# A recurrence kernel: six groups of preparation products issued one piece per step

### What is the reference?

```python
xz = layernorm(h) @ in_w                     # 192 -> 2 x 384
x_ssm, z = xz[..., :384], xz[..., 384:]
xc = silu(causal_conv(x_ssm, conv_w) + conv_b)
p  = xc @ xproj_w                            # B (64), C (64), dt (1)
dt = softplus(p[..., -1:] + dt_bias)
# per time step: h = exp(A*dt) * h + dt * B * xc ;  y = C . h   (384 channels x 64 states)
y  = (y + D * xc) * silu(z) @ out_w
```

### Which lines change?

In TensorE's `prepare` alone, some groups of products that were issued in one step are issued in two, in the same order and with the same semaphores at the last piece. Three input projections (two products each) and two of the four gate products (two halves each) have their second product one step later; B's 12 products are issued as 6 and 6; softplus's second pair of products becomes one and one, the last in the step that had been left free. The consumers on ScalarE and VectorE keep their steps.

```diff
-                elif s in (47, 50, 53):
-                    m = (s - 47) // 3
-                    after(pe, n1.T, b, KT)
-                    after(pe, conv, b, (TAPS - 1) * m)
-                    for k in range(KT):
-                        mm = pe.matmul(psP[:], in_w_sb[:, k, m * P:(m + 1) * P], xnT[:, k, :], start=(k == 0), stop=(k == KT - 1))
-                    mm.then_inc(x_mm.sem, 1)
-                elif s in (56, 59, 90, 93):
-                    c = {56: 0, 59: 1, 90: 2, 93: 3}[s]
+                elif s in (47, 48, 50, 51, 53, 54):
+                    m, k = divmod(s - 47, 3)
+                    if k == 0:
+                        after(pe, n1.T, b, KT)
+                        after(pe, conv, b, (TAPS - 1) * m)
+                    mm = pe.matmul(psP[:], in_w_sb[:, k, m * P:(m + 1) * P], xnT[:, k, :], start=(k == 0), stop=(k == KT - 1))
+                    if k == KT - 1:
+                        mm.then_inc(x_mm.sem, 1)
+                elif s in (56, 59, 60, 90, 93, 94):
+                    c, halves = {56: (0, (0, 1)), 59: (1, (0,)), 60: (1, (1,)), 90: (2, (0, 1)), 93: (3, (0,)), 94: (3, (1,))}[s]
...
-                    else:
+                    elif halves == (0,):
                         after(pe, z_gate, b, c)
-                    for k in range(KT):
+                    for k in halves:
                         mm = pe.matmul(psP[:, 0:DI], xnT[:, k, c * P:(c + 1) * P], in_w_sb[:, k, DI:2 * DI],
                                        start=(k == 0), stop=(k == KT - 1))
-                    mm.then_inc(z_mm.sem, 1)
+                    if k == KT - 1:
+                        mm.then_inc(z_mm.sem, 1)
...
-                elif s == 69:
-                    after(pe, c_copied, b, 1)
-                    for c in range(TC):
+                elif s in (69, 70):
+                    if s == 69:
+                        after(pe, c_copied, b, 1)
+                    for c in (2 * (s - 69), 2 * (s - 69) + 1):
                         for m in range(M3):
                             mm = pe.matmul(psP[:, c * NS:(c + 1) * NS], xc[:, m, c * P:(c + 1) * P], xproj_b[:, m, :],
                                            start=(m == 0), stop=(m == M3 - 1))
-                    mm.then_inc(b_mm.sem, 1)
-                elif 72 <= s < 72 + 3 * M3 and (s - 72) % 3 < 2:
+                    if s == 70:
+                        mm.then_inc(b_mm.sem, 1)
+                elif 72 <= s < 72 + 3 * M3:
...
+                    elif part == 1:
+                        pe.matmul(psP[:], ident[:], work_a[:, m, :], start=False, stop=False)
                     else:
-                        pe.matmul(psP[:], ident[:], work_a[:, m, :], start=False, stop=False)
                         pe.matmul(psP[:], ident[:], relu_x[:, m, :], start=False, stop=True).then_inc(dt_mm.sem, 1)
```

### Where does the old version spend its time?

The page is one execution under the profiler, slowest core; times in us unless marked ns, Lnnn a source line. Parts: engine busy times, 40 slices in busy tenths (PEclk is TensorE's granted clock), DMA queues, the critical chain, the costliest instruction groups (busy, mean ns, idle before and its releaser), DMA issues.

```text
span 7130.9 us, 119911 instructions
## 1 busy us (share of the span) xinstructions
PE 6192.1 (87%) x39920; PEld 4689.0 (66%) x39921; DVE 5332.4 (75%) x5594; ACT 4812.1 (67%) x9108; POOL 4396.0 (62%) x2633
## 2 busy tenths in 40 slices
PE   6999989989989989989989997696888888888887
PEld 4788788888788788788788886364344344344343
DVE  4898898898898898898888887123666566566566
ACT  5989899889889989989889996131333333423333
POOL 4999999999999999999999997121111111111111
PEclk9999999999999999999999998798899999989999
DMA  1111111121121111111111111412121121121221
GB/s 60 63 72 69 65 73 64 65 73 69 65 73 69 65 67 69 71 67 67 68 71 67 69 70 47 100 37 49 32 44 32 35 48 28 38 44 28 45 38 30
DMA packets 179802, 410.99 MB, mean 58 GB/s; under 512 B 18222, under 2 KB 138694, under 8 KB 146396
## 3 DMA queue, kind: packets, MB, share of 16 engines
q1 hardware_dynamic: 169372, 382.80, 18.0%
q0 software_dynamic: 9792, 20.10, 0.9%
HBM read 351.63 MB, written 51.21 MB: 56 GB/s over the span
## 4 chain that ended last, share of the span: by engine, by line
POOL 38%; issue 29%; PE 17%; DVE 8%; DMA 3%; ACT 2%; SPq 1%; DVEq 0%; POOLq 0%; ACTq 0%
POOL state L787 34%; PE psW L1998 4%; PE psW L1816 3%; POOL b_diag L791 2%; DMA ks<-parts_dram 2%; DVE neg_max L1442 2%; DVE state L1199 1%; PE psY L1826 1%; PE psY L1998 1%; PE psB L1896 1%; ACT decay L915 1%; DVE sl L1527 1%; PE psYT L1626 1%; POOL x_sorted L800 1%; PE psD L1616 1%
## 5 line engine op out<-in xcount | busy, mean ns | idle before, releaser
L787 POOL TENSOR_TENSOR state<-state,c_ring 128x1024 f32<-128x1024 f32 x1536 | 3663.9, 2407 | 298.7 <-DVE state L1199 291.8
L1199 DVE TENSOR_TENSOR_SCAN state<-decay,psD 128x1024 f32<-128x1024 f32 x1536 | 3420.0, 2271 | 379.7 <-PE psD L1617 301.1
L915 ACT ACTIVATE decay<-dt,a_neg 128x511 f32<-128x511 f32 x3072 | 2038.1, 713 | 336.2 <-DVE state L1199 330.0
L1616 PE MATMUL psD<-ident,dT 128*128 128x128 f32 x9216 | 1570.5, 280 | 282.1 <-DVE state L1199 270.9
L926 ACT ACTIVATE dT<-uT,bT 128x384 f32<-128x384 f32 x3072 | 1707.2, 605 | 2.4 <-PE psD L1617 2.2
L1626 PE MATMUL psYT<-ident,state 128*128 128x128 f32 x12288 | 1627.6, 277 | 53.6 <-POOL state L787 43.6
L1626 PEld LDWEIGHTS psYT<-ident,state 128*128 128x128 f32 x12288 | 1413.6, 143 | 83.8 <-POOL state L787 83.6
L1616 PEld LDWEIGHTS psD<-ident,dT 128*128 128x128 f32 x9216 | 1115.1, 144 | 511.6 <-DVE state L1199 363.1
L1617 PE MATMUL psD<-b_diag,uT 128*128 128x128 f32 x6144 | 1212.4, 280 | 0.0
L1617 PEld LDWEIGHTS psD<-b_diag,uT 128*128 128x128 f32 x6144 | 952.2, 196 | 0.0
L743 POOL TENSOR_TENSOR rstd<-vare,neg_half 128x4 f32<-128x4 f32 x33 | 33.4, 1012 | 812.1 <-DVE vare L1185 812.1
(11 more groups left out here) (281 smaller groups left out, 6675.5 us busy)
## 6 DMA issues: line engine op xcount, KB each, us to landing
c_ring<-c_dram SPq DMA_DIRECT2D x256, 1024.0 KB, 4.6
parts_dram<-parts SPq DMA_DIRECT2D x34, 576.0 KB, 3.7
qs<-parts_dram SPq DMA_DIRECT2D x102, 192.0 KB, 6.3
ks<-parts_dram SPq DMA_DIRECT2D x102, 192.0 KB, 6.7
xt_in<-x_sorted SPq DMA_DIRECT2D x72, 96.5 KB, 1.9
h_in<-h_dram SPq DMA_DIRECT2D x18, 384.0 KB, 3.4
y_in<-y_tok SPq DMA_DIRECT2D x18, 384.0 KB, 4.1
w_sb<-w SPq DMA_DIRECT2D x4, 1536.0 KB, 20.0
```

The costliest lines, as they stand in the source:

```text
L787: pool.tensor_tensor(state[v % STATES][:], state[v % STATES][:], by, ALU.mult).then_inc(weighed.sem, 1)
L915: last = act.activation(decay[v % DECAYS][:, j, 1:T], dt[par][:, m, 1:T], ACT.Exp, scale=a_neg[:, m, n:n + 1])
L1199: dve.tensor_tensor_scan(flat(state[v % STATES]), flat(decay[v % DECAYS]), flat(psD[v % 2]), 0.0, ALU.mult, ALU.add).then_inc(scanned.sem, 1)
L1616: pe.transpose(psD[v % 2][:, j, c * P:(c + 1) * P], dT[n % DRIVES][:, c, m * P:(m + 1) * P], ident[:])
```

### How fast was the old version?

| what | value |
|---|---|
| time, median of 3 runs | 7138.78 us (7137.55 to 7141.6) |
| profiled execution: time | 7132.64 us |
| profiled execution: span | 7130.9 us |
| busy share of the span: PE / DVE / ACT / POOL | 87% / 75% / 67% / 62% |
| one window in the recurrence, 268 to 536 us: PE busy | 247.11 us of 268 |
| the same window: DVE / ACT / POOL busy | 236.99 / 244.01 / 246.55 us |
| `weigh` on POOL, 1536 times | 3663.9 us, 2407 ns each |
| `scan` on DVE, 1536 times | 3420.0 us, 2271 ns each |
| chain that ended last, POOL `weigh` (line 787) | 34% of the span |

### What happened to the run time?

Run time went up by 0.98%.

| | before | after |
|---|---|---|
| median | 7138.43 us (7137.55 to 7141.6, 4 runs) | 7209.26 us (7199.68 to 7218.59, 4 runs) |
| profiled execution, span | 7130.9 us | 7206.4 us |
| `scan` on VectorE, idle before it for TensorE's drives | 301.1 us | 271.2 us |
| `weigh` on GpSimd, idle before it for a scan | 291.8 us | 361.9 us |

The changed kernel is slower: ratio 1.0098, 95% interval 1.0081 to 1.0116, which is 71 us or 4.7 us for each of the 15 batches that are prepared inside the recurrence. The table holds an oddity: the scans wait less for TensorE, as intended, and yet GpSimd waits more for the scans.

The account below looks back on a forecast made before the run. GpSimd's multiplications set the pace but starve on late scans while the next batch is prepared; 0.86 + 0.85 - 0.75 = 0.96 us per batch, 15 batches, 14 us, plus some favourable overlap, gave 7123 us, range 7102 to 7141.

Parts of the forecast that it names:

- Projections: Input projections: half a projection less ahead of a waiting scan gives about 0.85 us, which VectorE carries to the ACT-bound part.
- Second gate product: Its second half comes after the next step's drive and transposes, so ScalarE's tanh would wait about 0.75 us.
- Softplus: With its second pair of products issued one per step, the drive behind starts 0.86 us earlier, once per batch.
- B's products: The scan at 2198.96 waits for ScalarE's decay, so an earlier scan before it gains nothing.
- The way to the slower side: Each later second piece holds ScalarE, whose in-order decays delay scans: 1.5 us per batch net, 7161 us; chance of slower 0.10.

### Why was the prediction wrong?

The main cause of the outcome: halving the projections brought VectorE to its silu multiply (the one multiplication of a batch that completes silu) 0.6 us earlier (48.0 us behind the norm instead of 48.6), while GpSimd, which multiplies there without a pause, could not come earlier. This multiply, the one wide operation of VectorE in that part of the batch with both operands in SBUF, and GpSimd's multiplications do not run at the same time: one waits inside its row for the other's turn to end. In the changed kernel VectorE's lost its turn to one more GpSimd multiplication in every batch but the first: 5.03 us instead of 2.13 (medians). With the projections split alone the kernel took 7176.19 us against 7141.95 before; with TensorE's order as before and a 0.36 us operation on GpSimd two multiplications ahead of the one that competes, 7171.37 against 7141.82; with the whole change and GpSimd made to wait for the multiply, 7151.85 instead of the change's 7209.26.

- **Projections, "about 0.85 us, which VectorE, then without pause, carries on to the ACT-bound part"** (the part limited by ScalarE). This is the step that failed. The gain was there: the scan's wait behind the first projection fell from 1.21 to 0.35 us, and 0.6 us of that reached the silu multiply. But there VectorE did not carry it on: the multiply took 2.9 us longer. The forecast took VectorE's rows as fixed lengths; this row before read 2.13 us where the first batch, without GpSimd, has 1.76, and a GpSimd multiplication beside it was stretched to 3.87 us. Both were visible in the trace of before, and suggested that this row's length hangs on GpSimd.
- **Second gate product, 0.75 us of waiting on ScalarE.** The second half of the product was to come behind the next drive and to hold ScalarE's tanh that long. About right as long as the multiply is short: with gate, B and softplus split and the projections whole, the stretch from the silu multiply to the rounding inside softplus grew by 0.9 us per batch (28.3 to 29.2). In one batch of the changed kernel that tanh waited 2.90 us: TensorE, whose next product waits for the gate behind the multiply, had stood still for 3 us and then ran at a granted clock of 0.53, near its lower level of 1.2 GHz, for which the sum had no term. With the long multiply the late half cost 1.9 us in that stretch (34.0 us with all parts split, 32.1 with the gate products whole), more than twice the forecast.
- **Softplus, 0.86 us per batch, once**, since the drive behind its pair of products comes earlier. Measured 0.8 (40.8 to 40.0 us from the rounding to the product dt times xc), so the size held, though no run split softplus alone. Half was given back in the next stretch (41.6 to 42.0 us, up to the running batch's gate multiplication), which the sum did not have.
- **B's products gain nothing, since a scan behind them waits for ScalarE's decay.** That wait grew from 1.21 to 2.54 us: the earlier scan only waits longer for ScalarE.
- **The way to the slower side, that late second pieces hold ScalarE, 1.5 us per batch.** It exists, but it is not the main loss: with only the projections whole again, and every other late piece kept, the kernel took 7147.57 us. With only the gate products whole again it took 7219.44 us.

Even a multiply that kept its turn would not have made the forecast come true. The projections gained 0.6 us ahead of the multiply; with only the projections whole, softplus gained 0.8, and 0.4 behind it and 0.9 behind the gate were lost. Added up, an estimate of the gain with a kept turn is 0.1 us per batch in place of 0.96.

Left open: with the gate whole, the end of the running batch took 2.9 us longer per batch (111.2 to 114.1 us); TensorE's granted clock was 0.91 to 0.93 there in 13 of 14 batches, against 2 of 14 before, and why it fell is not shown. Nor is it shown why the turn goes with GpSimd's lateness two multiplications ahead; that it does is seen in all batches, also in one kernel that has both cases.

### What carries over to other kernels?

Before an engine is made earlier, look in its rows for an operation whose length varies between batches, and for a neighbour's row that is stretched beside it: such a pair may share something, and a new order in time can cost a whole instruction of the other engine. An order between two engines that matters is better held by a semaphore than left to chance. Here a wait of GpSimd, the engine that sets the pace, for the silu multiply of VectorE, beside which its row would have been stretched anyway, took back 0.8 of 1.0 per cent.

### What did the hardware show?

- VectorE's silu multiply and GpSimd's multiplication exclude each other: 1.76 us alone, 2.13 with a won turn (the GpSimd row then takes 3.87 us instead of 2.37), 5.03 with a lost one. The Trainium skill, SBUF — State Buffer, section "Who interferes with whom", says that a VectorE instruction with two SBUF inputs contends with a GpSimd instruction that reads SBUF. The Trainium skill, SBUF — State Buffer, section "SBUF: two separate sides", says that whichever of the two starts first has the shared pair of ports for the whole instruction, while the other is blocked. On the exclusion the trace agrees: a lost multiply ended at 2196.57, 1.72 us behind the end of the GpSimd multiplication (2194.85); on who goes first the starts of the rows do not follow the Trainium skill, and the measurement decides (next point).
- Which of the two goes first cannot be read from the starts of their rows. In the changed kernel the multiply's row starts at 2191.77, GpSimd's next multiplication at 2192.50, and GpSimd still goes first; with a 0.36 us operation ahead of the running GpSimd multiplication, the same multiply, starting 0.84 us ahead of GpSimd's next row (1625.15 against 1625.99), won (2.49 us, also the median). The start of a row is therefore not the order of the turn. In 135 batches of nine kernels the multiply won (80 times) where the GpSimd multiplication two before the competing one began 4.10 us or more ahead of it, and lost (55 times) at 4.07 us or less.
- A pause of 3 us on TensorE that was caused by another engine's lost turn was followed by 6.5 us at a granted clock of 0.53, and eight transposes took 1.92 us instead of 1.03. What the clock costs shows with the projections whole and all else split: TensorE's pause was 1.28 to 1.29 us in 14 batches alike; in 12 the clock of the 6.5 us that begin 5.2 us behind the multiply's start was 1.00, and from the multiply to the rounding inside softplus they took 29.0 us; in two it was 0.74 and 0.76, and they took 30.6 and 30.7.
